# Routing the tokens of an attention and mixture-of-experts block in two phases, 35 tiles of the first ahead of the second

## The chip, the cores and the metric

One core of one Trainium2 chip. The metric is the device time of one execution in microseconds, the median of several runs.

## The reference

Batch 4, 1024 tokens each, 128 channels, 16 heads of 8 channels, 8 experts of inner size 512, the best 2 of them for each token.

```python
def attn(x, weight):                      # y = x by heads: queries, keys are x itself
    scores = einsum('bhtk,bhsk->bhts', y, y) / sqrt(hs)
    o = einsum('bhts,bsc->bhtc', softmax(scores), x)     # every head weights all 128 channels
    return o.transpose(0, 2, 1, 3).reshape(b, t, nh * c) @ weight

def ffn(x, ...):
    h = x + einsum('bsh,oh->bso', layer_norm(x, ln1_g, ln1_b), attn_w)
    t = layer_norm(h, ln2_g, ln2_b).reshape(-1, H)
    logits = einsum('th,eh->te', t, gate_w)
    top_vals, top_idx = top_k(logits, 2)
    comb[token, top_idx] += softmax(top_vals)
    for e in range(8):
        g, u = einsum('th,ih->ti', t, gate_proj[e]), einsum('th,ih->ti', t, up_proj[e])
        out = out + comb[:, e:e + 1] * einsum('ti,hi->th', silu(g) * u, down_proj[e])
    return h + out.reshape(B, S, H)

x = x + layernorm(attn(layernorm(x), weight))
x = x + layernorm(ffn(layernorm(x), ...))
```

## The kernel before

The 4096 tokens are 32 blocks of 128 rows. Attention runs in 16 iterations of two head pairs, and the norms, the mixing product and the gate of finished blocks run two blocks at a time between its groups; the last 12 of the 32 blocks are left, whole or in part, for a tail behind attention. Then all tokens are routed at once: VectorE picks two experts for each token, ranks them (a product on TensorE and a scan over blocks), and turns the slots into lists of rows through one-hot products. The experts run over 71 tiles of 128 gathered rows each (64 full ones and up to 7 partly filled), in a software pipeline: in step j TensorE transposes the inner rows of tile j, makes the down product of tile j-1 and the gate/up products of tile j+2, and transposes the gathered rows of tile j+4. GpSimd gathers rows and scatters outputs by indirect DMA, and at the end both outputs of each token are loaded back, weighted and added.

Of the kernel before, what the change touches and what calls it, by code (L numbers as in the profile page):

```python
# [39 lines left out]
TAIL = ((slice(TAIL_MIX, TAIL_MIX + BANK), slice(TAIL_MIX + BANK, MID), slice(MID, NT)),  # L40
        (slice(TAIL_GATE, TAIL_GATE + BANK), slice(TAIL_GATE + BANK, MID), slice(MID, NT)))

TAIL_ROOTS = (slice(LAST, MID), slice(MID, NT), slice(LAST, MID), slice(MID, NT), slice(TAIL_MIX, MID), slice(MID, NT),
              slice(TAIL_GATE, TAIL_MIX), slice(TAIL_MIX, MID), slice(MID, NT))
LAST_ROOT = NB + len(TAIL_ROOTS)

END = tuple(slice(n, m) for n, m in zip((0, 4, 8, 16, 24, 28), (4, 8, 16, 24, 28, NT)))
# [12 lines left out]
NTILE = NT * TOPK + E - 1  # L60
UNROLL = 4
NPACK = -(-NTILE // UNROLL) + 2
# [4 lines left out]
CONSTS = 15  # L67
ARENA = 161 * 1024
# [8 lines left out]
CHUNK = 8  # L77
NCHUNK = TOPK * NT // CHUNK
HOT_RING = 3

# [8 lines left out]
def build(nc, x, w_attn, attn_wt, gate_wt, gu_w, down_w, ln_cols, out):  # L89
# [4 lines left out]
    with ctx:  # L94
# [14 lines left out]
        zn_dram = dram("zn_dram", [NB * T, C])  # L109
        gu_dram = dram("gu_dram", [2, P, E * 2 * F])  # L110

        back_dram = dram("back_dram", [TOPK * NB * T + NTILE * P, C])

# [25 lines left out]
        tile_no = sb("tile_no", [P, NTILE, E])  # L139
        silu_first = sb("silu_first", [P, 1])  # L140
        slot_no = sb("slot_no", [P, P])
        tile_row = sb("tile_row", [P, NTILE])
        choice_block = sb("choice_block", [P, TOPK * NT])
# [13 lines left out]
        def laid_out(offset, end):  # L157
# [3 lines left out]
            def place(name, shape, dt=F32):  # L161
# [41 lines left out]
        zn = at(136 * K, "zn", [P, NTAIL, C])  # L203
        z_t = at(142 * K, "z_t", [P, 2, T])
        z_t_flat = z_t[:].rearrange("p a t -> p (a t)")
        place = laid_out(0, 20 * K)
        work = [place(f"work{i}", [P, NT, E]) for i in range(2)]
        pick = [place(f"pick{i}", [P, NT, E]) for i in range(TOPK)]
        picked = place("picked", [P, NT, E], BF16)
        top = [place(f"top{i}", [P, NT]) for i in range(TOPK)]  # L210
        comb = [place(f"comb{i}", [P, NT]) for i in range(TOPK)]
        slot_f = [place(f"slot_f{i}", [P, NT]) for i in range(TOPK)]
        slot_i = [place(f"slot_i{i}", [P, NT], I32) for i in range(TOPK)]
        slot_low = [place(f"slot_low{i}", [P, NT], I32) for i in range(TOPK)]
        slot_col = place("slot_col", [P, TOPK, NT])
        slot_tile = place("slot_tile", [P, TOPK, NT])
        slot_hot = [z_t_flat.bitcast(BF16)[:, i * CHUNK * P:(i + 1) * CHUNK * P].rearrange("p (n s) -> p n s", s=P)
                    for i in range(HOT_RING)]
        tile_hot = [place(f"tile_hot{i}", [P, CHUNK, NTILE], BF16) for i in range(HOT_RING)]
        scan = [place(f"scan{i}", [P, NT, E]) for i in range(2)]  # L220
        over = place("over", [P, E, NT])
        past = place("past", [P, NTILE, E])
        tiles_e = place("tiles_e", [P, E])
        ends_e = [place(f"ends_e{i}", [P, E]) for i in range(2)]
        tile_e_f = place("tile_e_f", [P, NTILE])
        tile_e_pad = place("tile_e_pad", [P, 2 * UNROLL + NTILE + 3 * UNROLL])
        pack_f = [place(f"pack_f{i}", [P, NPACK]) for i in range(2)]
        pack = place("pack", [P, NPACK], I32)
        place = laid_out(150 * K, 157 * K)
        tile_ids = [place(f"tile_ids{i}", [P, CHUNK, 2, NTILE], BF16) for i in range(HOT_RING)]  # L230
        place = laid_out(20 * K, 24 * K)
        rows_hi = [place(f"rows_hi{i}", [P, P], F32R)[:] for i in range(UNROLL)]
        rows_lo = [place(f"rows_lo{i}", [P, P], F32R)[:] for i in range(UNROLL)]
        place = laid_out(157 * K, 160 * K)
        taken = place("taken", [P, NTILE])
        spare = place("spare", [P, NTILE])
        second = place("second", [P, NTILE])
        id_f = [place(f"id_f{i}", [P, NTILE]) for i in range(3)]
        token_of = place("token_of", [P, NTILE], I32)
        row_of = place("row_of", [P, NTILE], I32)  # L240
        assert arena + ARENA <= nc.sbuf_usable_end, (arena, nc.sbuf_usable_end)

        rows, rows_t, y_sb = ([zn[:, k * UNROLL + i, :] for i in range(UNROLL)] for k in range(3))

# [67 lines left out]
        mixed_psum = sem("mixed_psum")  # L312
        tail_logits_psum = sem("tail_logits_psum")
        picked_ready = sem("picked_ready")
        ranks_psum = sem("ranks_psum")
        gap_ready = sem("gap_ready")
        gap_exp = sem("gap_exp")
        slots_ready = sem("slots_ready")
# [55 lines left out]
        def each_tile(eng, step):  # L374

            for j in range(-LOOK, 2 * UNROLL):
                step(j // UNROLL, j % UNROLL)
            with eng.Fori(2, NTILE // UNROLL - 1) as it:
                for u in range(UNROLL):
                    step(it, u)  # L380
            for j in range((NTILE // UNROLL - 1) * UNROLL, NTILE + 2):
                step(j // UNROLL, j % UNROLL)

# [11 lines left out]
        def _(sp):  # L395
# [41 lines left out]
            def store_rows(m):  # L437

                need(sp, gate_step, N_GATE * m + 4)
                sp.dma_start(zn_dram[:].rearrange("(m n p) c -> m p n c", p=P, n=RB)[bass.ds(m, 1)].rearrange("a p n c -> (a p) n c"),  # L440
                             gate_zn[:]).then_inc(zn_stored, 16)
# [69 lines left out]
            for i, n in enumerate((slice(TAIL_GATE, MID), slice(MID, NT))):  # L511
                sp.wait_ge(norm_done, 3 + i)
                sp.dma_start(zn_dram[n.start * P:n.stop * P, :].rearrange("(n p) c -> p n c", p=P),
                             zn[:, n.start - TAIL_GATE:n.stop - TAIL_GATE, :]).then_inc(tail_stored, 16)
# [4 lines left out]
            for i, n in enumerate(END):  # L519
                for k in range(TOPK):  # L520
                    choices = slice((k * NT + n.start) * P, (k * NT + n.stop) * P)
                    sp.dma_start(back[k][:, n, :], back_dram[choices, :].rearrange("(n p) c -> p n c", p=P)).then_inc(back_loaded[i], 16)
# [10 lines left out]
        def _(pool):  # L533
# [51 lines left out]
            def more_constants():  # L585
# [5 lines left out]
                pool.iota(tile_no[:], pattern=[[1, NTILE], [0, E]], base=0, channel_multiplier=0,  # L591
# [3 lines left out]
                pool.iota(tile_row[:], pattern=[[1, NTILE]], base=0, channel_multiplier=0,  # L595
                          allow_small_or_imprecise_dtypes=True).then_inc(const_ready, 1)
                pool.iota(choice_block[:], pattern=[[1, TOPK * NT]], base=1, channel_multiplier=0,
# [3 lines left out]
                pool.iota(spare_row[:], pattern=[[P, NTILE]], base=TOPK * NB * T, channel_multiplier=1,  # L601
                          allow_small_or_imprecise_dtypes=True).then_inc(const_ready, 1)
# [15 lines left out]

            def iteration(it, low):
                if low == 0:  # L620
                    more_constants()
                if (m := item(it, low, 5)) is not None:
                    row_root("mix", mix_step, N_MIX * m + 1, mix_root, 2 * m)
                if 0 <= (n := 2 * (it - GU_FIRST) + 1) < NGU:
                    split_chunk(n)
                if (m := item(it, low, 6)) is not None:
                    row_root("gate", gate_step, N_GATE * m + 3, gate_root, 2 * m)
                if (m := item(it, low, 4)) is not None:
                    row_root("res", res_step, N_RES * m + 3, res_root, 4 * m)
                if (m := item(it, low, 4)) is not None:  # L630
# [7 lines left out]

            for i, n in enumerate(TAIL_ROOTS):
                root(n, NB + i)  # L640

            for c in range(NCHUNK):
                pool.wait_ge(hot_ready, c + 1)
                need(pool, ids_psum, c - HOT_RING + 1)
                blocks = choice_block[:, c * CHUNK:(c + 1) * CHUNK].unsqueeze(2).to_broadcast([P, CHUNK, NTILE])
                pool.tensor_tensor(tile_ids[c % HOT_RING][:, :, 0, :], tile_hot[c % HOT_RING][:], blocks, ALU.mult).then_inc(block_ids_ready, 1)


            pool.wait_ge(zn_stored, 16 * (ITERS - ROW_LAST + 1))
            pool.wait_ge(tail_stored, 32)  # L650
# [23 lines left out]
        def _(pe):  # L674
# [74 lines left out]
            def row_bank_free(it, low, par):  # L749

                if par == 0:
                    if (m := item(it, low, 5)) is not None:
                        need(pe, mix_t_ready, m + 1)
                    if (m := item(it, low, 7)) is not None:
                        need(pe, logits_copied, m + 1)
                else:
# [10 lines left out]
            def row_work(it, low, par):  # L767
# [16 lines left out]
                if par == 0 and (m := item(it, low, 7)) is not None:  # L784
# [4 lines left out]
                    last.then_inc(logits_psum, 1)  # L789

            pe.wait_ge(small_loaded, 48)

            def iteration(it, low):
                for par in range(2):
                    prev = (it, 0) if par else (it - 1, 1)
                    for k in range(GROUPS):
# [4 lines left out]
                        weighted(it, low, par, k)  # L801
                        if k in (0, 1) and not (low == 0 and par == 0):
# [8 lines left out]
            each_iteration(pe, iteration, ITERS - 1)  # L811
# [4 lines left out]
            tail_logits = ps_acc[1][:, 1, :]  # L816
            pe.wait_ge(head_added, 4 * NPAIR)

            pe.wait_ge(gate_t_ready, ITERS - 6)
            for n in range(RB):  # L820
                col = (TAIL_GATE - RB + n) * E
# [651 lines left out]
```

## Time and profile before

| | before |
|---|---|
| median of 3 runs | 1374.99 us (1374.68 to 1375.32) |
| the profiled execution, its own time | 1374.06 us |
| its span | 1372.3 us |
| mean granted TensorE clock | 0.956 |
| PE busy | 1234.1 us (90%) |
| DVE busy | 1109.1 us (81%) |
| ACT busy | 1098.0 us (80%) |
| POOL busy | 309.2 us (23%) |
| matmul records, gate/up products (L907) in the chain that ended last | 7% |
| down products (L895) in it | 4% |

PE is TensorE, DVE VectorE, ACT ScalarE, POOL GpSimd. In 40 equal slices of the span, busy tenths and the granted clock in tenths of full speed:

```profile
## 2 busy tenths in 40 slices
PE   2799999999999999999999999999994349999970
...
DVE  6988888889999999999999998989897774433338
ACT  5899999999999999999999999999990136666645
POOL 6400000001111201111111110000002166666645
PEclk9999999999999999999999999999997559999995
```

A slice is 34.3 us. Slices 31 to 33 hold the tail and the routing, the six behind them the expert tiles.

### The profile page before, as it was taken

To read this page: it belongs to the slowest core of one execution; us is meant where nothing else is said; L and a number is where in the kernel's file an instruction comes from. 1 tells how busy PE (TensorE), PEld (TensorE's weight loads), DVE (VectorE), ACT (ScalarE), POOL (GpSimd) and SP (SyncE) were. 2 spreads that over 40 slices of the span, in tenths; PEclk is the share of its full clock that TensorE was granted. 3 is DMA by queue.
4 is the path that set the end of the run, shared out by engine and by line. 5 is a ranking of instruction groups with operands and counts; after the bars stand their busy time and mean duration, and the time that the engine had idled before them with its cause. 6 is when DMAs were issued, how large, how long until landed. Compare 5 with 4: busy or idle time off the path is not lost.

```text
span 1372.3 us, 22306 instructions
## 1 busy us (share of the span) xinstructions
PE 1234.1 (90%) x6759; PEld 962.3 (70%) x6760; DVE 1109.1 (81%) x2022; ACT 1098.0 (80%) x1003; POOL 309.2 (23%) x352
## 2 busy tenths in 40 slices
PE   2799999999999999999999999999994349999970
PEld 1577777777777777777777777777773238888860
DVE  6988888889999999999999998989897774433338
ACT  5899999999999999999999999999990136666645
POOL 6400000001111201111111110000002166666645
PEclk9999999999999999999999999999997559999995
DMA  7421111232331324223241432212125001111125
GB/s 178 150 43 31 31 31 31 61 67 47 68 72 37 86 55 118 57 54 65 46 82 41 106 84 49 34 31 35 31 101 209 23 14 42 47 47 46 48 65 150
DMA packets 53809, 89.72 MB, mean 65 GB/s; under 512 B 12576, under 2 KB 33184, under 8 KB 52352
## 3 DMA queue, kind: packets, MB, share of 16 engines
q1 hardware_dynamic: 49216, 79.80, 25.2%
q0 software_dynamic: 4544, 9.32, 2.4%
q8 instruction: 24, 0.39, 0.1%
q14 instruction: 25, 0.20, 0.0%
HBM read 34.08 MB, written 20.38 MB: 40 GB/s over the span
## 4 chain that ended last, share of the span: by engine, by line
PE 87%; DVE 7%; issue 1%; ACT 1%; POOL 1%; DMA 1%; SPq 0%; ACTq 0%; DVEq 0%
PE ps_acc L724 37%; PE ps_acc L731 17%; PE ps_acc L745 8%; PE ps_s L700 8%; PE ps_s L907 7%; PE ps_acc L895 4%; PE ps_acc L888 2%; DVE acc L1099 1%; DVE tile_hot L1379 1%; DVE z_t L1377 1%; DVE e_hi L1250 1%; DVE stats L1089 1%; PE ps_acc L915 1%; DMA back<-back_dram 1%; PE ps_acc L778 1%
## 5 line engine op out<-in xcount | busy, mean ns | idle before, releaser
L1262 DVE TENSOR_TENSOR e_lo<-e_full,e_hi 128x2048 fp32r<-128x2048 f32 x256 | 593.9, 2320 | 62.7 <-ACT e_hi L1004 59.2
L996 ACT ACTIVATE e_full<-ps_s 128x2048 f32<-128x2048 f32 x256 | 481.9, 1882 | 69.0 <-PE ps_s L700 58.4
L724 PE MATMUL ps_acc<-e_hi,val_hi 128*128 128x512 f32 x1024 | 431.4, 421 | 0.0
L724 PE MATMUL ps_acc<-e_hi,val_lo 128*128 128x512 f32 x1024 | 403.2, 394 | 0.0
L1004 ACT ACTIVATE e_hi<-e_full 128x1536 fp32r<-128x1536 f32 x256 | 381.2, 1489 | 8.7
L731 PE MATMUL ps_acc<-e_lo,val_hi 128*128 128x512 f32 x1024 | 274.6, 390 | 0.0
L724 PEld LDWEIGHTS ps_acc<-e_hi,val_hi 128*128 128x128 f32 x1024 | 192.9, 188 | 91.2 <-issue 56.4
L731 PEld LDWEIGHTS ps_acc<-e_lo,val_hi 128*128 128x128 f32 x1024 | 192.7, 188 | 41.5
L724 PEld LDWEIGHTS ps_acc<-e_hi,val_lo 128*128 128x128 f32 x1024 | 193.7, 189 | 33.2
L1148 DVE SCALAR_TENSOR_TENSOR acc<-ps_acc,z_inv,acc 128x128 f32 (+1 forms) x512 | 144.0, 344 | 2.3
L1250 DVE CAST e_hi<-e_full 128x512 fp32r<-128x512 f32 x256 | 118.4, 462 | 30.9 <-ACT e_full L996 15.6
L700 PE MATMUL ps_s<-stack_r,stack_l 32*128 32x512 f32 x1024 | 130.4, 499 | 12.7 <-ACT e_full L996 10.3
L745 PEld LDWEIGHTS ps_acc<-w_all,ctx_t 128*128 128x128 f32 x1024 | 133.7, 191 | 11.7 <-issue 1.6
L745 PE MATMUL ps_acc<-w_all,ctx_t 128*128 (+1 forms) x1024 | 134.5, 275 | 1.2 <-ACT ctx_t L958 1.2
L607 POOL TENSOR_TENSOR var_res<-mv_res,eps_rows 128x2 f32<-128x2 f32 x24 | 5.0, 206 | 542.9 <-DVE mv_res L1163 542.9
L1421 DVE TENSOR_TENSOR rows_lo<-zn,rows_hi 128x128 fp32r<-128x128 f32 x71 | 20.8, 293 | 116.6 <-ACT rows_hi L1053 116.6
L700 PEld LDWEIGHTS ps_s<-stack_r,stack_l 32*128 32x128 f32 x1024 | 49.5, 183 | 74.6 <-issue 47.2
L1053 ACT ACTIVATE zn<-ps_acc,ln_sb 128x128 f32<-128x128 f32 x71 | 32.5, 457 | 79.6 <-PE ps_acc L915 79.6
L660 POOL DMA_INDIRECT back_dram<-zn,row_of x71 | 69.9, 985 | 47.4 <-DVE zn L1426 43.0
L656 POOL DMA_INDIRECT zn<-zn_dram,token_of x71 | 68.9, 970 | 28.0 <-PE ps_acc L915 17.0
L895 PE MATMUL ps_acc<-down_sb,inner_t 128*128 x568 | 75.1, 276 | 0.0
L958 ACT ACTIVATE ctx_t<-ps_acc 128x1024 f32<-128x1024 f32 x64 | 64.4, 1007 | 8.3 <-PE ps_acc L731 8.3
(185 smaller groups left out, 1162.5 us busy)
## 6 DMA issues: line engine op xcount, KB each, us to landing
stack_l<-xt SPq DMA_DIRECT2D x256, 64.0 KB, 2.4
stack_r<-xt SPq DMA_DIRECT2D x256, 64.0 KB, 2.4
gu_chunk<-gu_w SPq DMA_DIRECT2D x16, 256.0 KB, 3.6
gu_dram<-gu_chunk_hi SPq DMA_DIRECT2D x16, 256.0 KB, 2.9
gu_dram<-gu_chunk_lo SPq DMA_DIRECT2D x16, 256.0 KB, 3.1
gu_hi<-gu_dram SPq DMA_DIRECT2D x4, 1024.0 KB, 5.0
val_hi<-xn_dram SPq DMA_DIRECT2D x6, 512.0 KB, 3.4
val_lo<-xn_dram SPq DMA_DIRECT2D x6, 512.0 KB, 5.5
```

The source lines that it names most:

```text
L660: pool.indirect_dma_start(back_dram[:], bass.IndirectOffsetOnAxis(row_of[:, n:n + 1], 0), y_sb[n % UNROLL], None).then_inc(y_stored[n % UN ...
L700: last = pe.matmul(ps_s[:, u, :], stack_l[par][32 * u:32 * u + 32, s * P:(s + 1) * P], stack_r[par][32 * u:32 * u + 32, half * HALF:(half ...
L724: pe.matmul(ps_acc[half][:, head, :], v[par][:, s, :], e_hi[k % RING][:, u, :], start=(i == 0 and head not in begun), stop=False)
L731: last = pe.matmul(ps_acc[half][:, head, :], val_hi[par][:, s, :], e_lo[k % RING][:, u, :], start=False, stop=(i == 3 and u >= 2))
L745: last = pe.matmul(ps_acc[half][:, head, n * P:(n + 1) * P], ctx_t[:, head, half, n * P:(n + 1) * P], head_weights(it, par, head), start=T ...
L895: last = pe.matmul(ps_y[s % 2], inner_t[s % 2][:, n * P:(n + 1) * P], down_sb[:, bass.ds(down_e, 1), n, :].rearrange("p a c -> p (a c)"), ...
L907: last = pe.matmul(ps_gu[s % 2][:, part, :], row[s], w[:, bass.ds(gu_e, 1), cols].rearrange("p a f -> p (a f)"), start=(n == 0), stop=(n = ...
L996: act.activation(e_full[:, k % 2], ps_s[:], ACT.Exp, scale=SCALE).then_inc(exp_done, 1)
L1004: act.activation(e_hi[k % RING][:, 0:ACT_UNITS, :], e_full[:, k % 2, 0:ACT_UNITS, :], ACT.Copy).then_inc(hi_act, 1)
L1148: ins = dve.scalar_tensor_tensor(rows_sum, ps[:, head, n * P:(n + 1) * P], z_inv[:, head, half * 4 + n:half * 4 + n + 1], rows_sum, ALU.mu ...
L1250: dve.tensor_copy(hi[:, ACT_UNITS:, :], full[:, ACT_UNITS:, :]).then_inc(hi_dve, 1)
L1262: dve.tensor_tensor(lo[:], full, hi[:], ALU.subtract).then_inc(split_done, 1)
```

## The change

Routing is done twice, for blocks 0 to 13 (phase 1, 35 tiles) and for blocks 14 to 31 (phase 2, 43 tiles), so there are 78 tiles. The choice of experts, ranks and slots of phase 1 run between the groups of attention's last three iterations, its one-hots are made on GpSimd, and its 28 list products run before attention's last group. The first 36 steps of the tile loop are written out, and the tail (norms, mixing, gate) and the routing of phase 2 stand between them, a piece in each step. The scan over blocks becomes products with sums of four blocks. The tail's products take the place of the second output bank: the down product has one bank instead of two, and waits for the copy of the output before it. The weights of the two outputs are made behind the tiles.

```diff
...
+SPLIT = 14
+PHASES = 2
+BLOCKS = (slice(0, SPLIT), slice(SPLIT, NT))
+SIZE = (SPLIT, NT - SPLIT)
...
-NTILE = NT * TOPK + E - 1
+TILES = tuple(n * TOPK + E - 1 for n in SIZE)
+NTILE = sum(TILES)
+TILE_MAX = max(TILES)
+ROUTE = 13
+STATIC_STEPS = 36
...
-CHUNK = 8
-NCHUNK = TOPK * NT // CHUNK
+CHUNK = 6
+NCHUNK = TOPK * SIZE[1] // CHUNK
 HOT_RING = 3
...
+SIDE_T, GATE_T, RANKS_AT, HOT_AT, LISTS_AT = 6, 12, 19, 22, 29
+LOGITS_AT = GATE_T + 3
...
-        ps_mixed = [ps_acc[0][:, 0, :], ps_acc[0][:, 1, :], ps_acc[1][:, 0, :]]
-        ps_ids = ps_acc[0][:, 1, 0:2 * NTILE]
-        ps_y = [ps_acc[1][:, i, 0:C] for i in range(2)]
+        ps_y = ps_acc[1][:, 0, 0:C]
+        ps_beside_y = ps_acc[1][:, 0, C:]
+        ps_side = ps_acc[1][:, 1, :]
+        ranks_cols = RB * P + RB * E
+        ps_ranks = [ps_acc[0][:, 1, ranks_cols:ranks_cols + (SIZE[0] + 1) * E].rearrange("p (n e) -> p n e", e=E),
+                    ps_side[:, 0:(SIZE[1] + 1) * E].rearrange("p (n e) -> p n e", e=E)]
+        ps_ids = [ps_s[:, 0, 0:2 * TILES[0]], ps_side[:, 0:2 * TILES[1]]]
...
-            for j in range(-LOOK, 2 * UNROLL):
+            for j in range(-LOOK, STATIC_STEPS):
                 step(j // UNROLL, j % UNROLL)
-            with eng.Fori(2, NTILE // UNROLL - 1) as it:
+            with eng.Fori(STATIC_STEPS // UNROLL, NTILE // UNROLL - 1) as it:
                 for u in range(UNROLL):
                     step(it, u)
             for j in range((NTILE // UNROLL - 1) * UNROLL, NTILE + 2):
                 step(j // UNROLL, j % UNROLL)
+
+        def step_no(it, u):
+
+            return it * UNROLL + u if isinstance(it, int) and it * UNROLL + u < STATIC_STEPS else None
...
+            def one_hots(choices):
+
+                for c in choices:
+                    k, n = c // SIZE[0], c % SIZE[0]
+                    col, first = slot_col[0][:, k, n:n + 1], slot_tile[0][:, k, n:n + 1]
+                    pool.tensor_scalar(slot_hot_all[:, c, :], slot_no[:], col, None, ALU.is_equal)
+                    pool.tensor_scalar(tile_ids_all[:, c, 0, :], tile_row[:, 0:TILES[0]], first, float(c + 1), ALU.is_equal, ALU.mult)
+                    pool.tensor_scalar(tile_ids_all[:, c, 1, :], tile_row[:, 0:TILES[0]], first, row_no[:], ALU.is_equal, ALU.mult
+                                       ).then_inc(hot_all_ready, 1)
...
+            one_hots(range(18, TOPK * SIZE[0]))
+            root(TAIL_ROOTS[0], NB)
+
+            pool.wait_ge(zn_stored, 16 * SPLIT // RB)
             pool.wait_ge(lists_ready, 2)
             for j in range(-LOOK, NTILE + BEHIND):
+                if j in ROOT_BEFORE_STEP:
+                    i = ROOT_BEFORE_STEP[j]
+                    root(TAIL_ROOTS[i], NB + i)
                 if (n := j + LOOK) < NTILE:
+                    if n == TILES[0]:
+                        pool.wait_ge(zn_stored, 16 * (ITERS - ROW_LAST + 1))
+                        pool.wait_ge(tail_stored, 32)
+                        pool.wait_ge(lists_ready, 4)
 
                     need(pool, rows_psum, n - UNROLL + 1)
-                    pool.indirect_dma_start(rows[n % UNROLL], None, zn_dram[:],
+                    pool.indirect_dma_start(rows[n % UNROLL], None, zn_dram[int(n >= TILES[0])][:],
                                             bass.IndirectOffsetOnAxis(token_of[:, n:n + 1], 0)).then_inc(rows_loaded[n % UNROLL], 16)
                 if (n := j - BEHIND) >= 0:
                     pool.wait_ge(y_ready, n + 1)
-                    pool.indirect_dma_start(back_dram[:], bass.IndirectOffsetOnAxis(row_of[:, n:n + 1], 0),
+                    pool.indirect_dma_start(back_dram[int(n >= TILES[0])][:], bass.IndirectOffsetOnAxis(row_of[:, n:n + 1], 0),
                                             y_sb[n % UNROLL], None).then_inc(y_stored[n % UNROLL], 16)
...
+            def id_products():
+
+                pe.wait_ge(exp_done, 16 * ITERS)
+                pe.wait_ge(hot_all_ready, TOPK * SIZE[0])
+                for c in range(TOPK * SIZE[0]):
+                    last = pe.matmul(ps_ids[0], slot_hot_all[:, c, :], tile_ids_all[:, c].rearrange("p a j -> p (a j)"),
+                                     start=(c == 0), stop=(c == TOPK * SIZE[0] - 1))
+                last.then_inc(ids_all_psum, 1)
...
+                        if low == ITERS - 1 and par == 1 and k == GROUPS - 2:
+                            id_products()
...
+            def side_products(j):
+
+                if SIDE_T <= j < SIDE_T + len(MIX_GROUPS):
+                    transpose_group(j - SIDE_T)
+                if GATE_T <= j < GATE_T + len(GATE_GROUPS):
+                    transpose_group(len(MIX_GROUPS) + j - GATE_T)
+                if j == RANKS_AT:
+                    pe.wait_ge(z_t_ready, NGROUP)
+                    pe.wait_ge(window_ready, 2)
+                    rank_products(pe, 1).then_inc(ranks_psum, 1)
+                if HOT_AT + 2 <= j < HOT_AT + 2 + NCHUNK:
+                    id_chunk(j - HOT_AT - 2)
+
+            pe.wait_ge(pack_ready, 1)
...
+                j = step_no(it, u)
+                if j is not None:
+                    side_products(j)
+                if j == SECOND_PACK:
+                    pe.wait_ge(pack_ready, 2)
...
-                    need(pe, y_ready, j - 1)
+                    need(pe, y_ready, j)
+                    if isinstance(j, int) and j == 0:
+                        pe.wait_ge(head_added, 4 * NPAIR)
...
-                        last = pe.matmul(ps_y[s % 2], inner_t[s % 2][:, n * P:(n + 1) * P],
+                        last = pe.matmul(ps_y, inner_t[s % 2][:, n * P:(n + 1) * P],
                                          down_sb[:, bass.ds(down_e, 1), n, :].rearrange("p a c -> p (a c)"),
                                          start=(n == 0), stop=(n == FB - 1))
+                    now = step_no(it, u)
+                    if now is not None and SIDE_T < now <= SIDE_T + len(MIX_GROUPS):
+                        last = mix_group(now - SIDE_T - 1)
+                    if now is not None and GATE_T < now <= GATE_T + len(GATE_GROUPS):
+                        last = logits_group(now - GATE_T - 1)
                     last.then_inc(y_psum, 1)
...
+            def side_copies(j):
+
+                if SIDE_T <= j < SIDE_T + len(MIX_GROUPS):
+                    copy_group(j - SIDE_T)
+                if GATE_T <= j < GATE_T + len(GATE_GROUPS):
+                    copy_group(len(MIX_GROUPS) + j - GATE_T)
+                if HOT_AT + 1 <= j < HOT_AT + 1 + NCHUNK:
+                    c = j - HOT_AT - 1
+                    act.wait_ge(hot_ready, c + 1)
+                    need(act, ids_psum, c - HOT_RING + 1)
+                    act.activation(tile_ids[c % HOT_RING][:, :, 1, :], tile_hot[c % HOT_RING][:], ACT.Copy, scale=row_no[:]
+                                   ).then_inc(row_ids_ready, 1)
...
+                    if low >= ROUTE and (r := 2 * GROUPS * (low - ROUTE) + slot - GROUPS - 1) >= 0:
+                        route_first(r)
...
+            add_last_heads(0)
+            last_rows(slice(LAST, MID))
+            dve.wait_ge(ids_copied, 1)
+            make_lists(0, ids_sb)
+            add_last_heads(1)
...
+            def side_rows(j):
+
+                if j == -4:
+                    last_rows(second_half)
+                if j == -3:
+                    residual(first_half, 0)
+                if j == -2:
+                    moments(x_sb, first_half)
+                    dve.wait_ge(mix_copied, NITEM - 1)
+                    done(dve.tensor_tensor(acc[:, TAIL_GATE:TAIL_MIX, :], acc[:, TAIL_GATE:TAIL_MIX, :], mix_sb[:], ALU.add))
+                if j == -1:
+                    residual(second_half, 1)
+                if j == 0:
+                    moments(x_sb, second_half)
+                if j == 1:
+                    done(normalise(in_acc, x_sb, first_half, root_of(2)))
+                if j == 2:
+                    moments(acc, slice(TAIL_MIX, MID))
+                if j == 3:
+                    done(normalise(in_acc, x_sb, second_half, root_of(3)))
+                    moments(acc, slice(TAIL_GATE, TAIL_MIX))
+                if j == 4:
+                    moments(acc, second_half)
+                if j == 5:
+                    normalise(in_zn, acc, slice(TAIL_MIX, MID), root_of(4)).then_inc(norm_done, 1)
+                if j == 6:
+                    normalise(in_zn, acc, second_half, root_of(6)).then_inc(norm_done, 1)
+                if j == SIDE_T + 1:
+                    normalise(in_zn, acc, slice(TAIL_GATE, TAIL_MIX), root_of(5))
+                if j == SIDE_T + 2:
+                    moments(acc, slice(TAIL_MIX, MID))
+                if j == SIDE_T + 4:
+                    moments(acc, second_half)
+                if j == GATE_T - 1:
+                    normalise(in_zn, acc, slice(TAIL_MIX, MID), root_of(7)).then_inc(norm_done, 1)
+                if j == GATE_T:
+                    normalise(in_zn, acc, second_half, root_of(8)).then_inc(norm_done, 1)
+
+            def beside_y(j):
+
+                if SIDE_T < j <= SIDE_T + len(MIX_GROUPS):
+                    add_mixed(j - SIDE_T - 1)
+                if j == LOGITS_AT:
+                    dve.wait_ge(logits_copied, NITEM - 3)
+                    done(dve.tensor_copy(logits[:, TAIL_GATE - RB:, :],
+                                         ps_beside_y[:, 0:(NT - TAIL_GATE + RB) * E].rearrange("p (n e) -> p n e", e=E)))
+
+            def hot_chunk(c):
+
+                k, n = c * CHUNK // SIZE[1], slice(c * CHUNK % SIZE[1], c * CHUNK % SIZE[1] + CHUNK)
                 need(dve, ids_psum, c - HOT_RING + 1)
-                dve.tensor_tensor(slot_hot[c % HOT_RING], slot_no[:].unsqueeze(1).to_broadcast([P, CHUNK, P]),
-                                  slot_col[:, k, n].unsqueeze(2).to_broadcast([P, CHUNK, P]), ALU.is_equal)
-                dve.tensor_tensor(tile_hot[c % HOT_RING][:], tile_row[:].unsqueeze(1).to_broadcast([P, CHUNK, NTILE]),
-                                  slot_tile[:, k, n].unsqueeze(2).to_broadcast([P, CHUNK, NTILE]), ALU.is_equal).then_inc(hot_ready, 1)
-
-            dve.wait_ge(ids_psum, NCHUNK)
-            block_id, row_id = ps_ids[:, 0:NTILE], ps_ids[:, NTILE:2 * NTILE]
-            dve.tensor_copy(id_f[0][:], row_id)
-            dve.tensor_scalar(second[:], block_id, NT + 0.5, None, ALU.is_gt)
-            dve.tensor_scalar(taken[:], block_id, 0.5, -float(P), ALU.is_gt, ALU.mult)
-            done(dve.tensor_scalar(spare[:], block_id, 0.5, None, ALU.is_lt))
-            done(dve.scalar_tensor_tensor(id_f[0][:], block_id, float(P), id_f[0][:], ALU.mult, ALU.add))
-            dve.scalar_tensor_tensor(id_f[1][:], second[:], -float(NB * T), id_f[0][:], ALU.mult, ALU.add)
-            dve.tensor_tensor(id_f[2][:], id_f[0][:], taken[:], ALU.add)
-            done(dve.tensor_tensor(spare[:], spare[:], spare_row[:], ALU.mult))
-            dve.tensor_tensor(token_of[:], id_f[1][:], taken[:], ALU.add).then_inc(lists_ready, 1)
-            dve.tensor_tensor(row_of[:], id_f[2][:], spare[:], ALU.add).then_inc(lists_ready, 1)
-
-            done(dve.tensor_tensor(past[:], tile_no[:], ends[:].unsqueeze(1).to_broadcast([P, NTILE, E]), ALU.is_ge))
-            done(dve.tensor_reduce(tile_e_f[:], past[:], AXX, ALU.add))
-            done(dve.memset(tile_e_pad[:], 0.0))
-            done(dve.tensor_scalar(tile_e_pad[:, 2 * UNROLL:2 * UNROLL + NTILE], tile_e_f[:], float(E - 1), None, ALU.min))
-
-            for i in range(PACKED):
-                first = UNROLL - 1 + i
-                place = tile_e_pad[:, first:first + NPACK * UNROLL].rearrange("p (n u) -> p n u", u=UNROLL)[:, :, 0]
-                if i == 0:
-                    done(dve.tensor_copy(pack_f[0][:], place))
-                else:
-                    done(dve.scalar_tensor_tensor(pack_f[i % 2][:], place, float(E ** i), pack_f[(i + 1) % 2][:], ALU.mult, ALU.add))
-            dve.tensor_copy(pack[:], pack_f[(PACKED - 1) % 2][:]).then_inc(slots_ready, 1)
+                need(dve, row_ids_ready, c - HOT_RING + 1)
+                dve.tensor_tensor(slot_hot[c % HOT_RING][:], slot_no[:].unsqueeze(1).to_broadcast([P, CHUNK, P]),
+                                  slot_col[1][:, k, n].unsqueeze(2).to_broadcast([P, CHUNK, P]), ALU.is_equal)
+                dve.tensor_tensor(tile_hot[c % HOT_RING][:], tile_row[:].unsqueeze(1).to_broadcast([P, CHUNK, TILES[1]]),
+                                  slot_tile[1][:, k, n].unsqueeze(2).to_broadcast([P, CHUNK, TILES[1]]), ALU.is_equal).then_inc(hot_ready, 1)
+                dve.wait_ge(hot_ready, c + 1)
+                dve.tensor_tensor(tile_ids[c % HOT_RING][:, :, 0, :], tile_hot[c % HOT_RING][:],
+                                  choice_block[:, c * CHUNK:(c + 1) * CHUNK].unsqueeze(2).to_broadcast([P, CHUNK, TILES[1]]),
+                                  ALU.mult).then_inc(block_ids_ready, 1)
+
+            def route_second(j):
+
+                if j == LOGITS_AT:
+                    for stage in range(2):
+                        choose(1, 0, stage)
+                if j == LOGITS_AT + 1:
+                    for stage in range(2, 5):
+                        choose(1, 0, stage)
+                if j == LOGITS_AT + 2:
+                    for stage in range(3):
+                        choose(1, 1, stage)
+                if j == LOGITS_AT + 3:
+                    for stage in range(3, 5):
+                        choose(1, 1, stage)
+                    for stage in range(3):
+                        picked_sums(1, stage)
+                if j == RANKS_AT + 1:
+                    dve.wait_ge(ranks_psum, 2)
+                    for stage in range(4):
+                        place_experts(1, ps_ranks[1], stage)
+                if j == RANKS_AT + 2:
+                    place_experts(1, ps_ranks[1], 4)
+                    for stage in range(3):
+                        make_slots(1, stage)
+                if j == HOT_AT:
+                    for stage in range(3, 6):
+                        make_slots(1, stage)
+                    dve.wait_ge(slots_ready, 2)
...
+                if HOT_AT <= j < HOT_AT + NCHUNK:
+                    hot_chunk(j - HOT_AT)
+                if j == HOT_AT + NCHUNK:
+                    for stage in range(3):
+                        tile_experts(1, stage)
+                if j == LISTS_AT:
+                    dve.wait_ge(ids_psum, NCHUNK)
+                    make_lists(1, ps_ids[1])
+                if j == LISTS_AT + 1:
+                    for stage in range(3):
+                        make_pack(1, stage)
...
@@ -1423,9 +1704,21 @@
                     i, s, j = t
                     dve.wait_ge(y_psum, j + 1)
                     need(dve, y_stored[s], 16 * i)
-                    dve.tensor_copy(y_sb[s], ps_y[s % 2]).then_inc(y_ready, 1)
+                    if (now := step_no(it, u)) is not None:
+                        beside_y(now)
+                    dve.tensor_copy(y_sb[s], ps_y).then_inc(y_ready, 1)
+                if (now := step_no(it, u)) is not None:
+                    side_rows(now)
+                    route_second(now)
 
             each_tile(dve, step)
...
```

Not shown: `choose`, `picked_sums`, `place_experts`, `make_slots`, `tile_experts`, `make_pack` and `make_lists` are the routing of before, cut into stages and with the phase as an argument; `route_first` calls them for phase 1 from its step number. `mix_group`, `logits_group` and `transpose_group` are the products of the tail. The three parts of VectorE's step stand in the same order as before: the product of the inner rows, the low part of the gathered rows, the copy of the output.

## Rows read from the trace of the kernel before

**Rows 1.** Chain that ended last, attention's end to first tile: start us, us, what.
```profile
1037.05 0.92 PE ps_acc L731 x4
...
1119.90 0.14 DVE row_of L1393
...
1126.26 2.92 PE ps_s L907 x6
```

**Rows 2.** Timeline of one tile step: start us, us, engine, line, operation, tiles.
```profile
1201.14 0.27 PE L915 MATMUL ps_acc<-ident,zn 128*128 128x128 f32 x1
...
1201.68 1.06 PE L895 MATMUL ps_acc<-down_sb,inner_t 128*128 x8
...
1202.51 0.29 DVE L1421 TENSOR_TENSOR rows_lo<-zn,rows_hi 128x128 fp32r<-128x128 f32 x1 [1.70 <-ACT rows_hi L1053]
1202.72 0.29 DVE L1426 COPY zn<-ps_acc 128x128 f32<-128x128 f32 x1
...
1203.95 0.27 PE L915 MATMUL ps_acc<-ident,zn 128*128 128x128 f32 x1
```

More of the change, by code:

```diff
@@ L211, in build @@
[L211 to L218, printed above, removed]
@@ L228, in build @@
[L228 to L231, printed above, removed]
+        place = laid_out(0, 24 * K)
+        rows = [place(f"rows{i}", [P, P])[:] for i in range(UNROLL)]
+        comb = [place(f"comb{i}", [P, NT]) for i in range(TOPK)]
+        top = [place(f"top{i}", [P, NT]) for i in range(TOPK)]
+        tile_e_pad = place("tile_e_pad", [P, 2 * UNROLL + NTILE + 3 * UNROLL])
@@ L241, in build @@
+        phase_tensors(place, 1)
         assert arena + ARENA <= nc.sbuf_usable_end, (arena, nc.sbuf_usable_end)
-        rows, rows_t, y_sb = ([zn[:, k * UNROLL + i, :] for i in range(UNROLL)] for k in range(3))
         ps_s = ps("ps_s", [P, 4, HALF])
@@ L382, in each_tile, with flat, rank_products @@
                 step(j // UNROLL, j % UNROLL)
+        def step_no(it, u):
+            return it * UNROLL + u if isinstance(it, int) and it * UNROLL + u < STATIC_STEPS else None
+        def flat(t):
+            return t.rearrange("p n e -> p (n e)")
+        def rank_products(pe, i):
+            pe.matmul(flat(ps_ranks[i]), before[:], flat(picked_pad[i][:, WINDOW - 1:WINDOW + SIZE[i], :]), start=True, stop=False)
+            for first in range(0, SIZE[i], WINDOW):
+                last = pe.matmul(flat(ps_ranks[i][:, first + 1:SIZE[i] + 1, :]), ones[:],
+                                 flat(window_sums[i][:, 0:SIZE[i] - first, :]), start=False, stop=(first + WINDOW >= SIZE[i]))
+            return last
         def tile(it, u, off):
@@ L625, in iteration @@
                     split_chunk(n)
+                if low == ITERS - 1:
+                    pool.wait_ge(const_ready, CONSTS)
+                    pool.wait_ge(slots_ready, 1)
+                    one_hots(range(0, 8))
                 if (m := item(it, low, 6)) is not None:
@@ L629, in iteration @@
                     row_root("res", res_step, N_RES * m + 3, res_root, 4 * m)
+                if low == ITERS - 1:
+                    one_hots(range(8, 18))
                 if (m := item(it, low, 4)) is not None:
@@ L810, in _ @@
                 scores(0, 0, k)
-            each_iteration(pe, iteration, ITERS - 1)
+            each_iteration(pe, iteration, ROUTE)
             for head in range(2):
                 project(ITERS - 1, 1, 1, head)
[L816 to L821, printed above, removed]
-                pe.matmul(tail_logits[:, col:col + E], gate_t[:, n * P:(n + 1) * P], gate_wt_sb[:], start=True, stop=True)
@@ L856, in _, with transpose_group, mix_group @@
-            pe.matmul(ps_acc[1][:, 1, 0:NT * E], ones[:], flat, start=True, stop=True).then_inc(ranks_psum, 1)
-            for c in range(NCHUNK):
+            def transpose_group(g):
+                pe.wait_ge(norm_done, {0: 1, 1: 1, 2: 2, 3: 2, 4: 3, 5: 3, 6: 4}[g])
+                need(pe, z_t_ready, g)
+                n = (*MIX_GROUPS, *GATE_GROUPS)[g]
+                transposed(ps_side, zn[:, n.start - TAIL_GATE:, :], n.stop - n.start).then_inc(z_psum, 1)
+            def mix_group(g):
+                pe.wait_ge(z_t_ready, g + 1)
+                for n in range(MIX_GROUPS[g].stop - MIX_GROUPS[g].start):
+                    last = pe.matmul(ps_beside_y[:, n * P:(n + 1) * P], z_t[g % 2][:, n * P:(n + 1) * P], attn_wt_sb[:],
+                                     start=True, stop=True)
+                return last
@@ new lines, in tail_col, with logits_group @@
+            def tail_col(block):
+                return (block - (TAIL_GATE - RB)) * E
+            def logits_group(g):
+                pe.wait_ge(z_t_ready, len(MIX_GROUPS) + g + 1)
+                blocks = GATE_GROUPS[g]
+                if g == 0:
+                    pe.wait_ge(gate_t_ready, ITERS - 6)
+                    for n in range(RB):
+                        pe.matmul(ps_beside_y[:, n * E:(n + 1) * E], gate_t[:, n * P:(n + 1) * P], gate_wt_sb[:], start=True, stop=True)
+                for n in range(blocks.start, blocks.stop):
+                    z_block = z_t[(len(MIX_GROUPS) + g) % 2][:, (n - blocks.start) * P:(n - blocks.start + 1) * P]
+                    last = pe.matmul(ps_beside_y[:, tail_col(n):tail_col(n) + E], z_block, gate_wt_sb[:], start=True, stop=True)
+                return last
@@ new lines, in tile_experts @@
+            def tile_experts(i, stage):
+                first = 2 * UNROLL + sum(TILES[:i])
+                if stage == 0:
+                    done(dve.tensor_tensor(past[i][:], tile_no[:, 0:TILES[i], :], ends[i][:].unsqueeze(1).to_broadcast([P, TILES[i], E]), ALU.is_ge))
+                if stage == 1:
+                    done(dve.tensor_reduce(tile_e_f[i][:], past[i][:], AXX, ALU.add))
+                if stage == 2:
+                    done(dve.tensor_scalar(tile_e_pad[:, first:first + TILES[i]], tile_e_f[i][:], float(E - 1), None, ALU.min))
@@ L1361, in _ @@
-            done(dve.tensor_tensor(scan[b][:], scan[b][:], ps_acc[1][:, 0, 0:NT * E].rearrange("p (n e) -> p n e", e=E), ALU.add))
-            done(dve.tensor_tensor(ends_e[eb][:], ends[:], tiles_e[:], ALU.subtract))
-            done(dve.scalar_tensor_tensor(scan[b][:], over_tokens(ends_e[eb][:]), float(P), scan[b][:], ALU.mult, ALU.add))
-            choices = range(TOPK)
-            done([dve.tensor_tensor(work[k][:], pick[k][:], scan[b][:], ALU.mult) for k in choices][-1])
-            done([dve.tensor_reduce(slot_f[k][:], work[k][:], AXX, ALU.add) for k in choices][-1])
```

447 lines of the change are left out of this document (264 added, 183 removed).

## The prediction

> Around the change TensorE waits for routing. Attention's last products start at 1037.05 us, the row lists stand at 1119.90, and the first gate/up product starts at 1126.26, 6.4 us later [rows 1]. The change needs only blocks 0 to 13 for its first lists. I put those lists about 7 us behind attention's end, which itself moves back some 3 us under the added VectorE work, and the first gate/up product at about 1053: 73 us are removed.
>
> Two terms give this back. There are 78 tiles instead of 71; one tile takes 2.81 us (from one row transpose at 1201.14 to the next at 1203.95) [rows 2], so 7 x 2.81 = 20 us are added.
>
> The larger term is the output bank. The down product of tile k now waits until VectorE has copied the output of tile k-1. In VectorE's order that copy stands behind the low part of the rows of tile k+4, whose transposes end TensorE's step. In the rows, the transposes start at 1201.14, the low part at 1202.51, and the copy ends at 1202.72 + 0.29 = 1203.01; the down product that today starts at 1201.68 would start at about 1203.1 [rows 2]. From there to the next transposes are 2.27 us [rows 2]. That closes a cycle of about 1.97 + 2.27 = 4.25 us, against 2.81. It holds for about 74 tiles: 74 x 1.44 = 107 us. Most of the side work fits into the gaps that this cycle leaves on both engines; I add 8 us for what stands on the cycle itself (the mixing products behind the down product and their adds ahead of the copy). The end stays as it is.
>
> Sum: 1375 - 73 + 20 + 107 + 8 = 1437 us, slower.
>
> The strongest way to the other side: VectorE's copy comes early enough that the single bank costs nothing, and then 1375 - 73 + 20 + 8 gives 1330 us. The order of the instructions speaks against it. The range allows for a cycle between 4.0 and 4.4 us and for a later start of the first tile.

## The result, and the profile after

| | before | after |
|---|---|---|
| median | 1374.84 us (1374.32 to 1375.32, 4 runs) | 1474.14 us (1472.45 to 1474.59, 4 runs) |
| span of the profiled execution | 1372.3 us | 1472.3 us |
| mean granted TensorE clock | 0.956 | 0.974 |
| PE busy | 1234.1 us | 1268.5 us |
| first gate/up product starts | 1126.26 us | 1067.65 us |
| last down product ends | 1329.45 us | 1429.32 us |
| end of the span behind it | 42.9 us | 43.0 us |

The ratio is 1.072 (95% interval 1.0702 to 1.0739): the change makes the kernel 7.2% slower. The spans differ by 100.0 us. The first gate/up product starts 58.6 us earlier, from there to the end of the last down product it takes 361.7 us instead of 203.2 (+158.5), and the end is as long as before (+0.1).

The page after, busy tenths in 40 slices of 36.8 us and two of its groups (us busy, mean ns | idle before, releaser). The two groups are VectorE's low part of the rows and TensorE's down product:

```profile
PE   2899999999999999999999999999377777666660
...
DVE  6988888889999999999999999998363353222228
...
POOL 6300000002111021111111000059754344444434
PEclk9999999999999999999999999999789999999995
...
L1702 DVE TENSOR_TENSOR rows_lo<-rows_t,rows_hi 128x128 fp32r<-128x128 f32 x78 | 22.8, 292 | 220.1 <-ACT rows_hi L1194 219.9
...
L1015 PE MATMUL ps_acc<-down_sb,inner_t 128*128 x624 | 92.0, 292 | 93.3 <-DVE y_sb L1709 76.4
```

TensorE is at 6 to 7 tenths in the whole tile loop, where it was at 9 before, and VectorE falls to 2. No engine is busy all the time: they wait for each other. The 93.3 us of idle time stand ahead of the down product; 76.4 of them end with VectorE's copy of the output (y_sb), and the other 17 with ScalarE's copy of the transposed inner rows. Before, the down product had no idle time ahead of it:

```profile
L895 PE MATMUL ps_acc<-down_sb,inner_t 128*128 x568 | 75.1, 276 | 0.0
```

The chain that ended last, from attention's end to the first tile (it answers to [rows 1]):

```profile
1054.41 0.51 POOL tile_ids_all L703
...
1055.05 1.81 PE ps_s L895 x28
...
1058.40 0.20 DVE row_of L1476
...
1061.03 5.73 DMA rows<-zn_dram,token_of
...
1067.65 2.92 PE ps_s L1035 x6
```

Before, VectorE's lists and attention's last products stood here. Now the chain comes from GpSimd: the 28 list products start only when its last one-hot is written. TensorE's own rows in the timeline show the price, 19.21 us in which it waits with one of attention's groups still to do:

```profile
1034.77 1.07 PE L825 MATMUL ps_acc<-e_lo,val_hi 128*128 128x512 f32 x4
1055.05 1.79 PE L895 MATMUL ps_s<-tile_ids_all,slot_hot_all 128*128 128x70 bf16 x28 [19.21 <-POOL tile_ids_all L703]
```

One tile step after, in the timeline (it answers to [rows 2]):

```profile
1300.83 0.27 PE L1045 MATMUL ps_acc<-ident,rows 128*128 128x128 f32 x1
...
1301.98 0.29 DVE L1702 TENSOR_TENSOR rows_lo<-rows_t,rows_hi 128x128 fp32r<-128x128 f32 x1 [3.18 <-ACT rows_hi L1194]
1302.19 0.28 DVE L1709 COPY y_sb<-ps_acc 128x128 f32<-128x128 f32 x1
...
1302.68 1.15 PE L1015 MATMUL ps_acc<-down_sb,inner_t 128*128 x8 [1.14 <-DVE y_sb L1709]
...
1305.06 0.27 PE L1045 MATMUL ps_acc<-ident,rows 128*128 128x128 f32 x1
```

The order is that of [rows 2] with one difference: the down product no longer starts 0.54 us behind the row transposes (1201.68 against 1201.14) but 1.85 us behind them (1302.68 against 1300.83), about 0.2 us after the copy has ended at 1302.47. From there to the next transposes it takes 2.38 us. This step is the shortest of the four that repeat in the loop: 4.22 us, where the other three take about 4.6, 4.6 and 4.5.

### The profile page after: what moved, and what is told of

Read it like the earlier page. It is cut to its first block, busy times and chain, and to the rows that moved or that the text cites. A ratio compares the mean times of both kernels' runs of the same rounds, so it can differ in the third digit from the quotient of the medians.

```text
span 1472.3 us, 22467 instructions
## 1 busy us (share of the span) xinstructions
PE 1268.5 (86%) x6901; PEld 978.3 (66%) x6902; DVE 1103.7 (75%) x2059; ACT 1110.5 (75%) x1033; POOL 389.3 (26%) x457
## 4 chain that ended last, share of the span: by engine, by line
PE 76%; DVE 6%; POOL 6%; issue 5%; ACT 4%; DMA 1%; ACTq 0%; DVEq 0%; SPq 0%; POOLq 0%
PE ps_acc L818 32%; PE ps_acc L825 14%; PE ps_s L1035 7%; PE ps_acc L839 7%; PE ps_s L794 7%; PE ps_acc L1015 6%; ACT rows_hi L1194 2%; POOL slot_hot_all L701 2%; POOL tile_ids_all L703 2%; POOL tile_ids_all L702 1%; DVE y_sb L1709 1%; DVE e_lo L1545 1%; DVE acc L1244 1%; DVE e_hi L1533 1%; PE ps_acc L1045 1%
## 5 line engine op out<-in xcount | busy, mean ns | idle before, releaser
L1702 DVE TENSOR_TENSOR rows_lo<-rows_t,rows_hi 128x128 fp32r<-128x128 f32 x78 | 22.8, 292 | 220.1 <-ACT rows_hi L1194 219.9
L1194 ACT ACTIVATE rows_t<-ps_acc,ln_sb 128x128 f32<-128x128 f32 x78 | 35.7, 458 | 193.3 <-PE ps_acc L1045 193.2
L1015 PE MATMUL ps_acc<-down_sb,inner_t 128*128 x624 | 92.0, 292 | 93.3 <-DVE y_sb L1709 76.4
L1015 PEld LDWEIGHTS ps_acc<-down_sb,inner_t 128*128 128x128 f32 x624 | 78.2, 196 | 110.0 <-issue 110.0
L1293 DVE SCALAR_TENSOR_TENSOR acc<-ps_acc,z_inv,acc 128x128 f32<-128x128 f32 (+1 forms) x512 | 143.9, 344 | 2.3
L754 POOL DMA_INDIRECT back_dram<-y_sb,row_of x78 | 78.9, 1012 | 143.3 <-DVE y_sb L1709 135.6
L750 POOL DMA_INDIRECT rows<-zn_dram,token_of x78 | 77.0, 987 | 34.9 <-issue 21.1
```

The source lines that it names most:

```text
L754: pool.indirect_dma_start(back_dram[int(n >= TILES[0])][:], bass.IndirectOffsetOnAxis(row_of[:, n:n + 1], 0), y_sb[n % UNROLL], None).then ...
L1015: last = pe.matmul(ps_y, inner_t[s % 2][:, n * P:(n + 1) * P], down_sb[:, bass.ds(down_e, 1), n, :].rearrange("p a c -> p (a c)"), start=( ...
L1293: ins = dve.scalar_tensor_tensor(rows_sum, ps[:, head, n * P:(n + 1) * P], z_inv[:, head, half * 4 + n:half * 4 + n + 1], rows_sum, ALU.mu ...
```

## Experiments

Four kernels, all timed on one chip beside the kernel before, whose median there is 1374.15 us (1373.85 to 1375.09, 8 runs). The changed kernel was not timed again with them; comparisons with it use its 1474.14 us from above, where the kernel before took 1374.84.

### One output bank in the kernel before

Nothing of the change but its bank: routing, tail and 71 tiles are those of before.

```diff
-                    need(pe, y_ready, j - 1)
+                    need(pe, y_ready, j)
...
-                        last = pe.matmul(ps_y[s % 2], inner_t[s % 2][:, n * P:(n + 1) * P],
+                        last = pe.matmul(ps_y[0], inner_t[s % 2][:, n * P:(n + 1) * P],
...
-                    dve.tensor_copy(y_sb[s], ps_y[s % 2]).then_inc(y_ready, 1)
+                    dve.tensor_copy(y_sb[s], ps_y[0]).then_inc(y_ready, 1)
```

> The kernel before with one thing changed: every down product writes the same output bank and waits for the copy of the output before it; routing, tail and 71 tiles stay. Theory (the copy stands behind the low part of rows that TensorE transposes at the end of its step, so bank and order close a cycle): the step goes from 2.81 to about 4.45 us for some 67 tiles, the first gate/up product stays at 1126 us, and the time is about 1375 + 67 x 1.62 = 1483 us. Rival (the long steps of the changed kernel come from its side work, its later gathers or its second phase, and the one bank costs little): 1375 to 1390 us.

Measured: 1485.47 us, ratio 1.081 (1.0792 to 1.0828). The timeline of one step in this kernel:

```profile
1155.63 1.15 PE L895 MATMUL ps_acc<-down_sb,inner_t 128*128 x8 [1.27 <-DVE zn L1426]
...
1159.15 0.29 DVE L1421 TENSOR_TENSOR rows_lo<-zn,rows_hi 128x128 fp32r<-128x128 f32 x1 [3.18 <-ACT rows_hi L1053]
1159.36 0.28 DVE L1426 COPY zn<-ps_acc 128x128 f32<-128x128 f32 x1
...
1159.98 0.48 PE L895 MATMUL ps_acc<-down_sb,inner_t 128*128 x2 [1.28 <-DVE zn L1426]
```

The step is 4.35 us (1159.98 - 1155.63; the last line shows two of its eight products), and the first gate/up product still starts at 1126.27. There is no side work here and no second phase, so these are not what makes the steps long: one bank under VectorE's old order costs 111 us by itself.

### The copy ahead of the low part of the rows, in the changed kernel

```diff
             def step(it, u):
...
+                if t := tile(it, u, -1):
+                    i, s, j = t
+                    dve.wait_ge(y_psum, j + 1)
...
+                    dve.tensor_copy(y_sb[s], ps_y).then_inc(y_ready, 1)
                 if t := tile(it, u, LOOK):
...
                     dve.tensor_tensor(rows_lo[s], rows_t[s], rows_hi[s], ALU.subtract).then_inc(rows_lo_ready, 1)
-                if t := tile(it, u, -1):
-                    i, s, j = t
-                    dve.wait_ge(y_psum, j + 1)
...
-                    dve.tensor_copy(y_sb[s], ps_y).then_inc(y_ready, 1)
```

> The changed kernel with its one output bank kept, but VectorE copies the output of tile j-1 before it makes the low part of the rows of tile j+4, in every step. Theory (the order makes the cycle): the quiet steps behind the 36 written-out ones go back to about 2.9 us, the first gate/up product stays at 1067.7 us, and the time is 1474 - 74 x 1.6 = 1356 us, up to 1370 because side work that the long steps hid may now show. Rival (a single bank as such, or the side work, sets the step): quiet steps stay above 4 us and the time stays above 1440 us.

Measured: 1369.43 us, ratio to the kernel before 0.9965 (0.9951 to 0.9979), and 104.7 us less than the changed kernel, at the upper end of what was expected. Its page has this for the down product:

```profile
L1015 PE MATMUL ps_acc<-down_sb,inner_t 128*128 x624 | 84.4, 279 | 1.0 <-DVE y_sb L1703 1.0
```

With the bank still single, 1.0 us of idle time is left of 93.3. Behind the written-out steps the row transposes are 2.82 us apart again, as before, and the copy ends 0.7 us ahead of the down product that needs its bank:

```profile
1251.68 0.28 DVE L1703 COPY y_sb<-ps_acc 128x128 f32<-128x128 f32 x1
...
1252.12 0.27 PE L1045 MATMUL ps_acc<-ident,rows 128*128 128x128 f32 x1
...
1252.67 1.06 PE L1015 MATMUL ps_acc<-down_sb,inner_t 128*128 x8
...
1254.95 0.27 PE L1045 MATMUL ps_acc<-ident,rows 128*128 128x128 f32 x1
```

This kernel also shows what the side work costs once nothing hides it: its row transposes reach from 1063.93 to 1314.21, 250.3 us, where 77 steps of 2.82 are 217.1.

Two stretches of its chain among the written-out steps (start, us, what):

```profile
1085.31 1.18 DVE stats L1234 x6
1086.62 0.43 DVE mv L1237 x5
1087.40 1.36 POOL rstd L609
1088.94 1.03 POOL rows L750
1090.28 1.01 POOL back_dram L754
1091.60 0.71 POOL rstd L609
1092.50 2.56 DMA rows<-zn_dram,token_of
...
1097.03 1.12 DVE zn L1244 x4
...
1098.19 0.55 PE ps_acc L860 x3
```

Two kinds of wait stand there. GpSimd takes the root of a norm only when VectorE has its moments, and the gather of the next tile's rows stands behind that root in GpSimd's order. So TensorE's row transposes wait, and the steps that end in such a wait take 4.3 to 4.6 us. At 1097.03 VectorE normalises the tail's rows, and TensorE, which must transpose them ahead of the tile's own work, waits until it is done; that step takes 6.31 us, and the next one of its kind 7.87.

### Ten of the 28 one-hots on VectorE, in the changed kernel

```diff
-            one_hots(range(18, TOPK * SIZE[0]))
             root(TAIL_ROOTS[0], NB)
...
+            dve.wait_ge(slots_ready, 1)
+            for c in range(18, TOPK * SIZE[0]):
+                k, n = c // SIZE[0], c % SIZE[0]
+                col, first = slot_col[0][:, k, n:n + 1], slot_tile[0][:, k, n:n + 1]
+                dve.tensor_scalar(slot_hot_all[:, c, :], slot_no[:], col, None, ALU.is_equal)
+                dve.tensor_scalar(tile_ids_all[:, c, 0, :], tile_row[:, 0:TILES[0]], first, float(c + 1), ALU.is_equal, ALU.mult)
+                dve.tensor_scalar(tile_ids_all[:, c, 1, :], tile_row[:, 0:TILES[0]], first, row_no[:], ALU.is_equal, ALU.mult
+                                  ).then_inc(hot_all_ready, 1)
             add_last_heads(0)
```

> The changed kernel, but the one-hots of the last 10 of the 28 choices of phase 1 are made on VectorE behind attention's last group instead of on GpSimd. Theory (TensorE's 19.2 us of waiting before attention's last group is for GpSimd's one-hots, and the first tile starts later by nearly all of it): the list products start near 1041 instead of 1055 us, the first gate/up product near 1054 instead of 1067.7, and the time falls by 12 to 15 us to about 1460. Rival (the first tile waits for the rows of the tail, the weights or the gathers, so that the idle time costs nothing): the first gate/up product stays within 3 us of 1067.7 and the time above 1470.

Measured: 1466.37 us (1463.8 to 1468.88), ratio to the kernel before 1.0674 (1.0656 to 1.0692), 7.8 us less than the changed kernel, whose runs lie between 1472.45 and 1474.59. The chain:

```profile
1039.82 0.19 DVE slot_hot_all L1573
...
1045.11 0.22 DVE tile_ids_all L1575
1045.33 0.14 issue
1045.46 1.79 PE ps_s L894 x28
...
1059.13 2.60 PE ps_s L1034 x6
```

The list products start 9.6 us earlier (1045.46 against 1055.05) and the first gate/up product 8.5 us earlier (1059.13 against 1067.65). That is well past the 3 us of the rival, so GpSimd's one-hots do set the start. It is less than the 12 to 15 us expected, because VectorE came to its part only at 1039.82, behind its own last split of attention's scores, and took 5.5 us for it.

### Both together

> The copy before the low part, and the 10 one-hots on VectorE, together in the changed kernel. If the cycle and the one-hots are all that made it slower, both gains add: about 1356 - 14 = 1342 us, faster than the kernel before by some 2.4%. If the side work between the steps costs what routing in two phases was to save, the time is 1375 us or more.

Measured: 1364.32 us, ratio to the kernel before 0.9924 (0.9908 to 0.9941), 0.8% below it where 2.4% were expected. It is 5.1 us less than with the copy's place alone, and the first gate/up product starts at 1061.25 us. The row transposes need 251.0 us here (1058.95 to 1310.0), as with the copy alone. So the two gains nearly add: 109.8 us together, 104.7 and 7.8 one by one. Two things keep this kernel 22 us above the expected 1342. About 13 of them are what the copy's place alone had already missed (1369.4 against 1356), because the expectation priced no side work in the written-out steps. The other 9 are the one-hots, which gave 5 us of the expected 14.

## Why the prediction was right in its direction and wrong in its size

The prediction was 1437 us with a range of 1407 to 1457; 1474.14 us were measured. The main cause of the slowdown is the one that it named: with a single output bank the down product waits for a copy that VectorE makes late, and moving that copy forward takes the kernel from 1474 to 1369 us. The missing 37 us come from four places: about 15 from the start of the first tile, 11 from waits of the side work, 8 from the length of the cycle, and 3.6 from the first five steps of the pipeline, which fill more slowly than before.

**The single output bank closes a cycle with VectorE's order: right, and the main cause.** The prediction said that the down product of a tile must now wait for the copy of the output before it, that this copy stands behind the low part of the rows that TensorE transposes at the end of its step, and that a step would grow from 2.81 to 4.25 us. In the changed kernel the written-out steps without side products take 4.37 us and the looped ones 4.48 on average. With the bank alone made single in the kernel before, and all else as it was, the time rises from 1374 to 1485 us. With the copy moved ahead of the low part in the changed kernel, and the bank still single, the time falls from 1474 to 1369 us and the step behind the written-out part is 2.82 us. The single bank costs almost nothing when the copy comes early; the order cost nothing when there were two banks. It takes both. The Trainium skill's page "PSUM — Partial Sum Buffer", section "PSUM bank collisions raise a hardware error", says that TensorE writing a bank that VectorE reads is an error and no stall, which is what the wait for the copy guards against; no run here shows it, since all of them keep the wait.

**The length of the cycle: a little short.** The prediction read 1.87 us from the transposes to the end of the copy, allowed 0.1 from there to the down product, and 2.27 from the down product to the next transposes. In the changed kernel the first part is 1.64 us in the written-out steps and in every fourth looped one, and 1.87 in the other looped ones. The hand-over from the copy to the down product takes 0.20 to 0.35 us, and the last part 2.38. So one part came out shorter and two longer, which makes 4.37 us written out and 4.48 in the loop. In the kernel with the copy moved the last part is 2.28 us where TensorE does not wait and 2.37 where it does, so a length read from a TensorE that never stops is 0.1 us short for one that is released anew in each step. From the sixth row transposes on, the cycle lengthens 72 steps by 115 us in all (their times less the side work below, against 2.82 each); 107 were predicted.

**Seven tiles more: right.** 7 x 2.82 = 20 us.

**The side work costs 8 us: this step failed.** The prediction held that most of the side work would fit into the gaps of the cycle, and counted only the products and adds that stand beside the down product. In the changed kernel twelve written-out steps are longer than 4.37 us, by 18.6 us in all. The nine with the mixing and gate products and their adds and copies make 7.7 of them, as predicted. The other 10.9 stand in three steps of 8.0, 8.1 and 7.9 us, in which TensorE waits for side work before it can do the tile's own. Two of them wait until VectorE has normalised the tail's rows for TensorE's transposes, and the third until VectorE has prepared the chosen experts of the second phase for the rank products. The chain of the first (L1244 is VectorE's norm, L860 the transposes of the tail's rows, L1006 those of the inner rows, L1015 the down product):

```profile
1099.88 0.80 DVE zn L1244 x3
1100.68 0.04 issue
1100.72 0.88 PE ps_acc L860 x3
1101.60 0.85 PE ps_acc L1006 x4
1102.45 1.71 PE ps_acc L1015 x8
```

Seen from the kernel with the copy moved the side work is dearer: without the cycle its gaps are gone, gathers of rows wait as well, because they queue on GpSimd behind the root of a norm that waits for VectorE's moments, and the 77 steps take 33 us more than 77 times 2.82. So the cycle hid part of the side work, and mending the cycle gave back 102.6 us in the steps (352.9 us from the first to the last row transposes against 250.3) and not 115.

**The first gate/up product at 1053 us: this step failed, by 14.6 us.** It came at 1067.65. Attention's groups moved back by only 0.6 us under VectorE's added work, where 3 were allowed (the second-last group's last products start at 1034.77, against 1034.17). But ahead of the last group TensorE waits 19.2 us for the one-hots of 28 choices, which GpSimd makes in three operations each. The prediction never put a price on them. With ten of them moved to VectorE the list products started 9.6 us earlier, the first gate/up product 8.5 us earlier, and the kernel took 1466.4 us. The groups of GpSimd from 960 to 1056 us (us busy, mean ns):

```profile
L701 POOL TENSOR_SCALAR slot_hot_all<-slot_no,slot_col 128x128 bf16<-128x128 f32 x28 | 27.9, 995 | 0.0
L703 POOL TENSOR_SCALAR tile_ids_all<-tile_row,slot_tile,row_no 128x35 bf16<-128x35 f32 x28 | 25.0, 894 | 2.1
L702 POOL TENSOR_SCALAR tile_ids_all<-tile_row,slot_tile 128x35 bf16<-128x35 f32 x28 | 22.1, 788 | 1.8
```

They are 75 us of work on GpSimd, begun at 974.5 and ended at 1054.9 us, but TensorE had ended the group ahead of them at 1035.8, 61 us after their beginning. At the pace that they have when VectorE leaves them alone they would take about 47 us and, with the 3 us of norms between them, end near 1025: an estimate from the medians of this trace, and no run tested it. What made them late is that 15 of the 84 operations were held up beside VectorE's large subtractions, by some 30 us together, as shown below. Of the 14.6 us 11.8 lie ahead of the row lists (which stand at 1058.40, not at 1046.6) and 2.9 behind them. There the gather of the rows takes 5.73 us in the chain, where the median in the loop is 2.5, while 1024 KB of down weights are being loaded; whether the load is the reason was not tested.

**What of the gain was real.** With the copy moved forward and ten one-hots on VectorE the two-phase kernel takes 1364.3 us, 0.8% under the kernel before. The strongest way to the other side, as the prediction had it (1330 us with the cycle gone), was 39 us too fast against the 1369.4 of the kernel with the copy moved: its first gate/up product starts at 1067.2, 14 us later than forecast, and its side work costs some 25 us more.

**The clock has no part in the cycle, and a small one in the long steps.** From 1200 to 1425 us the granted clock is 1.00, the level of 2.4 GHz, as it is in the kernel before from 1150 to 1320. So the wait that makes the loss is one that TensorE spends idle, not one in which it runs slowly. Behind each of the three long waits of the side work the granted clock is 0.67 to 0.69 for some 5 us, so part of them ran at 1.2 GHz. In the chain above the eight down products take 1.71 us where 1.15 are usual, and from the down product to the next transposes these steps take 3.1 to 3.2 us instead of 2.38, about 0.8 us each.

## What to carry to other kernels

Before a buffer goes from two copies to one, follow the order of the engine that frees it: if the copy stands there behind something that needs the end of the same step of the producer, the two engines take turns instead of overlapping, and each step pays the whole way around. The cure can be an order and no memory: here moving one copy ahead of another instruction was worth 105 us. And work that is moved to an idle engine needs its own sum of operations times duration against the time it is given, and a look at what queues behind it. The durations must be those that the operations have beside the work of the other engines: here the one-hots of 28 choices would, by the estimate above, have fitted into the 61 us that they had at their undisturbed pace (47 us), and they took 80.

## What the runs showed of the hardware that was not expected

GpSimd's small operations take four to six times as long when they begin beside VectorE's large subtraction of two SBUF operands. The timeline of the changed kernel:

```profile
1026.22 2.29 DVE L1545 TENSOR_TENSOR e_lo<-e_full,e_hi 128x2048 fp32r<-128x2048 f32 x1
1026.45 2.54 POOL L701 TENSOR_SCALAR slot_hot_all<-slot_no,slot_col 128x128 bf16<-128x128 f32 x1
...
1033.39 0.61 POOL L701 TENSOR_SCALAR slot_hot_all<-slot_no,slot_col 128x128 bf16<-128x128 f32 x1
```

The one-hot that begins 0.23 us behind the subtraction takes 2.54 us, the same one in a quiet moment 0.61. Of the 84 operations for the lists of the first phase 15 begin while such a subtraction runs, 0.1 to 0.5 us behind its start. All 15 take 2.1 to 2.9 us, and each ends 0.3 to 0.9 us behind the subtraction's end. The operations that are already under way when a subtraction begins take 0.8 us at most. The Trainium skill's page "GPSIMD Engine Reference", section "Key points", says that GpSimd shares its SBUF interfaces with VectorE and contends with VectorE instructions that have two SBUF inputs; the trace agrees. Undisturbed, a choice takes 1.67 us from one to the next (medians of 0.61, 0.43 and 0.50 us and what stands between them). That makes 28 x 1.67 = 47 us, where 80 us pass from the first to the last.

Handing a step from VectorE to TensorE through a semaphore took 0.20 to 0.35 us from the end of the copy to the start of the product. In the looped steps the step length repeats with a period of four tiles (4.22, 4.61, 4.60, 4.49 in the changed kernel; 4.22, 4.61, 4.59, 4.60 in the kernel before with one bank), and the written-out ones take 4.37. In the three longer steps ScalarE starts on the transposed rows 0.44 us behind the transposes instead of 0.31; why it does was not followed up.
